# Residual x kept in one place on chip, scans and opening of a perceiver layer in another order

### Which function is being tuned?

```python
# x: (16, 64, 1024) f32; ctx: (16, 1601, 256) f32; causal mask: of ctx only the first 64 rows count
def xattn(q, latent_kv):              # 16 heads of 64
    k, v = split(latent_kv @ Wkv_expand.T)
    return softmax(mask(heads(q @ Wq.T) @ heads(k).T / 8)) @ heads(v) @ Wout.T
def attn(x):                          # 16 query heads, one key and value head of 64
    q, k, v = split(x @ w_qkv + b_qkv)
    return softmax(mask(q @ k.T / 8)) @ v @ w_fc + b_fc
def ffn(x):                           # ternary weights in groups of 64, hidden 4096
    h = square(relu(x @ ternary(W_fc).T))
    return rms_norm(h) @ ternary(W_proj).T
x = x + xattn(layernorm(x), ctx)
x = x + attn(layernorm(x))
x = x + ffn(layernorm(x))
```

### What was edited?

x has one place (`xs` at XT + 32768) in which it stays from its first load to the spill before the feed-forward part; the reload from DRAM, the first spill and the return into `xd` are gone, with the semaphores that told of them. GpSimd adds all four quarters of the wide bias as soon as the second set of normalised tiles is made, before its first ternary scaling. The bias and the second and third blocks of self-attention's weights are loaded at other points. In the cross rounds the squares of the scans stand at the start of ScalarE's round; the squares of the context stand after the next weights' high parts, those of the value weights at the end of round 1; the two sums over partitions (`bound_sums`, `take_sums`) stand inside rounds 2 and 7. In the opening the first two tiles of x are followed by the context and the key and value weights, whose projections stand ahead of the third tile's transposes, and the statistics of tiles 2 and 3 stand behind them on VectorE. The row sums of the probabilities are made ahead of the low parts of the output. ScalarE calls Exp once on a dummy before the first round of self-attention.

```diff
@@ -168,13 +169,13 @@
         SUMS = 3 * NB + 1
-        scanned = at("scanned", XT + 32768, [P, SUMS], F32)
-        rowsq = at("rowsq", XT + 32896, [P, NB], F32)
-        rowfield = at("rowfield", XT + 32928, [P, 2], I32)
-        q_scale = at("q_scale", XT + 32960, [P, NB, 2], F32)
-        qkv_scale = at("qkv_scale", XT + 33024, [P, 2], F32)
-        rowexpo = at("rowexpo", XT + 33056, [P, 1], I32)
-        junk = at("junk", XT + 36864, [P, KD, P], F32)
+        scanned = at("scanned", CX + 16384, [P, SUMS], F32)
+        rowsq = at("rowsq", CX + 16512, [P, NB], F32)
+        rowfield = at("rowfield", CX + 16544, [P, 2], I32)
+        q_scale = at("q_scale", CX + 16576, [P, NB, 2], F32)
+        qkv_scale = at("qkv_scale", CX + 16640, [P, 2], F32)
+        rowexpo = at("rowexpo", CX + 16672, [P, 1], I32)
+        junk = at("junk", SCR + 16384, [P, KD, P], F32)
         largest = at("largest", CONST + 3840, [P, 4], F32)
@@ -184,8 +185,7 @@
-        xs = at("xs", SCR, [P, TT, D], F32)
-        xd = at("xd", XT, [P, TT, D], F32)
+        xs = at("xs", XT + 32768, [P, TT, D], F32)
@@ -204,7 +204,7 @@
         ct = [at("ct_hi", CX, [P, KC, T], F32R), at("ct_lo", CX + 8192, [P, KC, T], F32R)]
-        bias_wide = at("bias_wide", CX, [P, D], F32)
+        bias_wide = at("bias_wide", WB + 16384, [P, D], F32)
         swt = [at("swt_hi", CX + 4096, [P, KD, P], F16), at("swt_lo", CX + 8192, [P, KD, P], F16)]
@@ -361,8 +360,7 @@
             def add_bias(j):
-                pool.wait_ge(x_pair[j], 32)
-                part = xd[:, :, cols(j, WIDE)]
+                part = xs[:, :, cols(j, WIDE)]
                 nc.gpsimd.tensor_tensor(part, part, bias_wide[:, cols(j, WIDE)].unsqueeze(1)
@@ -375,23 +373,14 @@
-            for b in range(2, NB):
-                if b > 2:
-                    scale_ternary(b - 3, (b + 1) % 2)
-            scale_ternary(NB - 3, 1)
-            scale_ternary(NB - 2, 0)
+            pool.wait_ge(xn_ready, 2 * TT)
             pool.wait_ge(bias_wide_in, 16)
-            add_bias(0)
-            add_bias(1)
-            scale_ternary(NB - 1, 1)
-            add_bias(2)
-            scale_ternary(NB, 0)
-            scale_ternary(NB + 1, 1)
-            add_bias(3)
-            for c in range(NB + 2, READY - 1):
+            for j in range(4):
+                add_bias(j)
+            for c in range(READY - 1):
                 scale_ternary(c, c % 2)
             pool.wait_ge(ow_split, NB)
-            normalise(2, xd)
+            normalise(2, xs)
@@ -550,28 +539,30 @@
             project(0, [k_[:, 1] for k_ in kvt], ct, range(KC), KC)
-            tile_transposes(0, 2)
-            tile_transposes(0, 3)
             project(1, [k_[:, 0] for k_ in kvt], ct, range(KC), KC)
...
             weight_group(0)
-            weight_group(1)
-            half = groups_made()
+            spare_group([wnat[:, 4 + m, :] for m in range(4)])
+            tile_transposes(0, 2)
+            tile_transposes(0, 3)
+            wait_groups(groups_made())
+            pe.wait_ge(v_ready, 1)
+            project(0, wt[0], xt, range(2), KD, (0,))
             tile_transposes(0, 4)
-            wait_groups(half)
-            pe.wait_ge(v_ready, 1)
-            project(0, wt[0], xt, range(3), KD, (0,))
+            project(0, wt[0], xt, (2, 3), KD, (0,))
             tile_transposes(0, 5)
-            project(0, wt[0], xt, range(3, 5), KD, (0,))
+            project(0, wt[0], xt, (4, 5), KD, (0,))
             tile_transposes(0, 6)
-            project(0, wt[0], xt, range(5, 7), KD, (0,))
+            project(0, wt[0], xt, (6,), KD, (0,))
             tile_transposes(0, 7)
+            tiles = groups_made()
             project(0, wt[0], xt, (7,), KD, (0,))
+            wait_groups(tiles)
+            project(0, wt[0], xt, range(4), KD, (1,))
             weight_rows_scaled(1)
...
             weight_group(1)
-            wait_norm()
-            project(0, wt[0], xt, range(KD), KD, (1,))
+            project(0, wt[0], xt, range(4, KD), KD, (1,))
@@ -588,6 +579,8 @@
                 q(2)
+                if t in (2, NB - 1):
+                    bound_sums(2 if t == 2 else 3, 1 if t == 2 else 2)
                 if attend:
@@ -623,11 +616,8 @@
             cross_round(1, 1, False)
-            bound_sums(2, 1)
             for t in range(2, NB):
                 cross_round(t, t % 2, True)
-                if t == NB - 2:
-                    bound_sums(3, 2)
@@ -905,12 +895,14 @@
             def load_tile(i):
...
-            for i in range(4):
+            for i in range(2):
                 load_tile(i)
...
             load_w(kvnat[:, 1, :], rows_of(wkv, NB), kvnat_in)
+            for i in range(2, 4):
+                load_tile(i)
             load_w(flat, rows_of(wq, 0), wnat_in)
@@ -942,30 +934,14 @@
-            def back(dst, src, j):
-                sp.dma_start(dst[:, :, cols(j, WIDE)], src[:, :, cols(j, WIDE)]).then_inc(x_pair[j], 16)
-
-            for t in range(4):
-                load_wout(t)
-
-            sp.wait_ge(o_hi, 2 * NB)
-            back(xs, x_rows, 0)
-            load_wout(4)
-            for j in range(1, 4):
-                back(xs, x_rows, j)
-            for t in range(5, NB):
+            for t in range(NB):
                 load_wout(t)
...
             load_w(wnat[:, :, :], cols_of(wqkv, 0), wnat_in)
-            sp.wait_ge(x_added, 1)
-            sp.dma_start(spill, xs[:, :, :]).then_inc(x_spilled, 16)
             sp.wait_ge(w_split, 2)
...
-
-            sp.wait_ge(k_ready, NB + 1)
-            sp.dma_start(kT[HD:P, :], kT[0:HD, :]).then_inc(kdup_in, 16)
             sp.dma_start(bias_wide[:, :], bfc.partition_broadcast(P)).then_inc(bias_wide_in, 16)
@@ -1011,12 +987,15 @@
-            sp.wait_ge(x_spilled, 16)
+            load_w_block(2)
+            sp.wait_ge(k_ready, NB + 1)
+            sp.dma_start(kT[HD:P, :], kT[0:HD, :]).then_inc(kdup_in, 16)
             load_out_block(0)
...
             for t in range(2, NB):
-                load_w_block(t)
+                if t > 2:
+                    load_w_block(t)
                 load_wf(t)
@@ -1027,12 +1006,7 @@
-            sp.wait_ge(q_ready, 2 * NB)
-            sp.wait_ge(x_spilled, 16)
-            for j in range(4):
-                back(xd, spill, j)
-                if j == 0:
-                    load_out_block(4)
+            load_out_block(4)
             load_wf(NB + 1)
@@ -1053,7 +1027,7 @@
             sp.wait_ge(x_added, 2)
-            sp.dma_start(spill, xd[:, :, :]).then_inc(x_spilled, 16)
+            sp.dma_start(spill, xs[:, :, :]).then_inc(x_spilled, 16)
             keep_ternary(READY - 2)
@@ -1133,8 +1107,8 @@
-            def weight_high(u, g):
-                round_high(wt[u][0][:, 4 * g:4 * g + 4, :], (4, P), w_hi)
+            def weight_high(u, g, in_spare=False):
+                round_high(wt[u][0][:, 4 * g:4 * g + 4, :], (4, P), w_hi, in_spare)
@@ -1196,18 +1170,19 @@
             deviations(0, 0)
-            deviations(0, 1)
             norm(0, range(2))
...
             weight_row_squares(0)
-            deviations(0, 2)
+            deviations(0, 1)
             take_projection(0, vT, v_ready)
-            norm(0, (2, 3))
             weight_rows_up(0)
             weight_high(0, 0)
-            weight_high(0, 1)
+            weight_high(0, 1, True)
+            norm(0, (2, 3))
+            deviations(0, 2)
+            take_projection(1, kT, k_ready)
             norm(0, (4,))
@@ -1217,13 +1192,16 @@
             weight_high(1, 1)
-            take_projection(1, kT, k_ready)
...
             def cross_round(t, u, attend):
                 kv_weight_high()
+                if t in (2, NB - 1):
+                    banks.skip(1)
+                for i in scans_in(t):
+                    scan_square(i)
                 if attend:
@@ -1233,10 +1211,6 @@
                     out_high(0, t - 2)
-                else:
-                    row_squares(ctxnat, 0)
-                    act.wait_ge(wv_in, 16)
-                    row_squares(wvnat, NB)
                 if t < NB - 1:
@@ -1244,14 +1218,15 @@
                     out_weight_high(0)
+                if not attend:
+                    row_squares(ctxnat, 0)
+                    act.wait_ge(wv_in, 16)
                 take_projection(u, qT, q_ready, q_scale[:, t, 1:2])
-                for i in scans_in(t):
-                    scan_square(i)
                 take_projection(1 - u, kT, k_ready)
...
                 take_projection(u, vT, v_ready)
-                if t in (1, NB - 2):
-                    banks.skip(1)
+                if not attend:
+                    row_squares(wvnat, NB)
@@ -1347,12 +1322,12 @@
             norm_by_quarters(1)
+            nc.scalar.activation(spent[:, :], ones[:, :], ACT.Exp)
             natural_high(1, 2 * NB + 1)
...
             act.wait_ge(proj_done, proj.now())
-            act.wait_ge(x_spilled, 16)
             for n in range(HALVES):
@@ -1507,7 +1482,9 @@
```

(90 more changed lines are left out.)

### What does the profiler show before the change?

One profiled execution on the slowest core, in us unless ns is written; L12 is line 12 of the kernel. 1 busy time (PEld: TensorE's weight loads), 2 busy tenths in 40 slices (PEclk: granted clock), 3 DMA queues, 4 the chain that ended last, 5 costly groups with the idle time before them and its releaser, 6 DMA issues.

```text
span 1030.3 us, 20788 instructions
## 1 busy us (share of the span) xinstructions
PE 990.6 (96%) x8826; PEld 703.9 (68%) x8826; DVE 687.4 (67%) x1141; ACT 523.2 (51%) x911; POOL 263.5 (26%) x136
## 2 busy tenths in 40 slices
PE   7879999999999999989999999999999999999998
PEld 6546666688996545568887444444446999999997
DVE  7534554554465499886997999999987665565601
ACT  3566566541123445542224877877799434444410
POOL 2100000000011011124323566566566222222200
PEclk9989999999999999999999999999999999999999
DMA  8423432016114532326415333332443645636431
GB/s 276 140 92 132 152 121 94 22 62 205 42 42 184 154 93 83 119 77 215 123 53 227 121 123 114 111 133 93 133 133 124 214 154 168 195 131 207 153 110 45
DMA packets 76156, 133.21 MB, mean 129 GB/s; under 512 B 5984, under 2 KB 44896, under 8 KB 75808
## 3 DMA queue, kind: packets, MB, share of 16 engines
q1 hardware_dynamic: 76064, 131.88, 38.9%
HBM read 102.24 MB, written 29.36 MB: 128 GB/s over the span
## 4 chain that ended last, share of the span: by engine, by line
PE 79%; DVE 8%; ACT 7%; issue 3%; DMA 2%; SPq 1%; POOL 0%; DVEq 0%; POOLq 0%
PE pj L865 22%; PE pj L814 21%; PE pj L451 15%; PE pj L641 10%; PE tr L418 6%; ACT scan L1182 3%; PE sc L528 2%; PE sc L505 2%; DMA ctxnat<-in_ctx 1%; DVE wb L1710 1%; DVE gsum L1707 1%; DMA wnat<-in_L_attn_w_qkv 1%; DVE xd L1761 1%; PE sc L438 1%; ACT qT L1119 1%
## 5 line engine op out<-in xcount | busy, mean ns | idle before, releaser
L865 PE MATMUL pj<-ternP,hsplit 128*128 128x256 bf16 x2048 | 228.1, 273 | 0.0
L374 POOL TENSOR_TENSOR wb<-wb,gscale 128x1024 bf16<-128x1024 bf16 x64 | 124.1, 1938 | 374.8 <-DVE wb L1712 374.8
L865 PEld LDWEIGHTS pj<-ternP,hsplit 128*128 128x128 f16 x2048 | 199.2, 98 | 22.6
L641 PE MATMUL pj<-owt,ot_hi 128*128 128x256 f16 x1024 | 172.0, 275 | 3.5 <-DVE xd L1761 3.3
L814 PE MATMUL pj<-xf_hi,ternP 128*128 128x512 f16 x512 | 154.9, 379 | 0.0
L814 PE MATMUL pj<-xf_lo,ternP 128*128 128x512 f16 x512 | 154.9, 379 | 0.0
L451 PE MATMUL pj<-xt_hi,wboth 128*128 128x512 f16 x512 | 148.6, 384 | 3.8 <-ACT kT L1119 2.3
L641 PE MATMUL pj<-owt,ot_lo 128*128 128x256 f16 x512 | 140.6, 275 | 0.0
L1293 ACT ACTIVATE turned<-tr,up 128x128 bf16<-128x128 bf16 x256 | 69.3, 382 | 98.1 <-PE tr L418 98.1
L641 PEld LDWEIGHTS pj<-owt,ot_hi 128*128 128x128 f16 x1024 | 99.9, 99 | 16.4 <-DVE xd L1761 3.2
L1707 DVE TENSOR_REDUCE gsum<-wb 128x16 f32<-128x1024 bf16 x64 | 77.6, 1212 | 47.1 <-ACT wb L1278 46.9
(11 more groups left out here) (170 smaller groups left out, 1383.3 us busy)
## 6 DMA issues: line engine op xcount, KB each, us to landing
wf<-in_L_ffn_W_fc SPq DMA_DIRECT2D x32, 512.0 KB, 4.0
ternary_kept<-turned SPq DMA_DIRECT2D x64, 256.0 KB, 2.0
ternP<-ternary_kept SPq DMA_DIRECT2D x64, 256.0 KB, 2.9
wf<-in_L_ffn_W_proj SPq DMA_DIRECT2D x32, 512.0 KB, 4.8
scan<-in_L_attn_w_qkv SPq DMA_DIRECT2D x9, 512.0 KB, 4.6
xs<-in_x SPq DMA_DIRECT2D x8, 512.0 KB, 10.1
wnat<-in_L_xattn_Wq SPq DMA_DIRECT2D x8, 512.0 KB, 6.4
scan<-in_L_xattn_Wout SPq DMA_DIRECT2D x8, 512.0 KB, 5.5
```

What stands on the lines that cost most here:

```text
L374: nc.gpsimd.tensor_tensor(part, part, gscale[u][:, :].unsqueeze(2).to_broadcast([P, GR, GROUP]), ALU.mult).then_inc(tern_ready, 1)
L641: last = nc.tensor.matmul(part, ot[op][:, k, i * P:(i + 1) * P], owt[pair][:, :, wp, k, :], start=(k == 0 and op == wp and i % 2 == 0), st ...
L865: last = nc.tensor.matmul(pj[s][n][:, (i % 2) * WIDE:(i % 2 + 1) * WIDE], hsplit[:, blk, part, i * P:(i + 1) * P], ternP[c // 2 % 2][:, :, ...
```

### How long did it take before?

| what | value |
| --- | --- |
| profiled execution | 1032.42 us, span 1030.3 us |
| PE busy | 990.6 us (96%) |
| DVE busy | 687.4 us (67%) |
| ACT busy | 523.2 us (51%) |
| POOL busy | 263.5 us (26%) |
| DMA | 133.21 MB moved, mean 129 GB/s |
| GpSimd's bias adds (L366), 128x2048 f32 | 4, mean 4516 ns, between 458 and 535 us |
| 560.00 to 1030.00 us | PE busy 467.07 of 470.00 us |

### Did it help?

New time over old: 0.978, so faster.

The changed kernel took 1010.0 us (median of 4 runs, 1009.14 to 1011.27) against 1032.37 us (1032.08 to 1034.31) of the kernel before on the same chip: a ratio of 0.978, 95% interval 0.9763 to 0.9797, 22.4 us faster. It lies in the forecast range, 4.5 us under the forecast time.

A forecast was written before the change was run, and what follows sets the result against it. TensorE was taken to bound the kernel, the gain being its waits before 560 us. Terms of 2.5, 7.5, 4.5, 2 and 3.5 us sum to 20, taken as 18: 1014.5 us predicted, range 1007 to 1023.

The forecast's parts named there:

- Cross rounds: Cross-attention: squares and scans on ScalarE no longer hold back queries and keys; net 7.5 us in the first round, 4.5 us later.
- The two new waits: Cross rounds: one batch of squares back in front of the queries, about 2 us; value sums and squares might delay round 2.
- Bias adds: Second output projection: GpSimd's adds stall VectorE; moved to about 336 to 356 us, with the earlier row sums 3.5 us.
- the strongest way to a slower kernel: Start of self-attention: 18 us of bias adds stall VectorE, the ternary chain runs late, round 2 is delayed: 1036 us; slower 0.03.
- Start of self-attention: Start of self-attention: weights come earlier without the spill and the Exp table is loaded ahead; 2 us gained.
- Opening: Opening: context lands about 3.3 us earlier with two tiles of x fewer ahead; later tiles still need statistics, so 2.5 us.
- a discount of 2 for waits that reappear: Whole kernel: the terms' sum of 20 us was taken as 18 us, for waits that reappear.

### Why the forecast of direction and size held, and which of its terms missed

**The main cause.** The kernel is bound by TensorE, and the change took waits of TensorE away, most of all in cross-attention: 11.0 of the 22.9 us by which the profiled span fell were won between the first cross round and the seventh, 7.0 between the last scores and the first feed-forward product, 4.1 at the start of self-attention, 1.1 just before the last scores; the opening lost 0.3. 15.3 us were idle time and 7.6 us matmuls at half clock, as TensorE's busy time fell from 990.6 to 983.0 us for the same 8826 matmuls.

**Cross rounds: forecast 12 us, found 11.0.** I had said that ScalarE's squares and scans stand in front of what TensorE needs next. With both batches of row squares alone put back, the changed kernel took 1014.7 instead of 1010.0 us, TensorE waited 6.2 us for the next query weights and the clock from 50 to 80 us was 0.89; with the scans alone put back between queries and keys it took 1016.5 us, a middle round 22.4 instead of 21.65 us, and the way from round 2's scores to round 7's 114.7 instead of 109.9 us (113.8 before). By the trace the first round gave 7.1 us and the later ones 3.9, where 7.5 and 4.5 were forecast. The two new waits were there as well: 2.3 us for the queries in round 1, forecast as 2, and 0.9 us lost in round 2.

**Bias adds: forecast 3.5 us together with the row sums, found 8.1.** The row sums' share is 1.1 us, read from the trace alone: before the last scores TensorE had waited 2.1 us for a low part of the output; that wait is gone, and one of 1.1 us for the queries stands in its place. The mechanism was right: an add of 4.5 us on GpSimd holds an instruction of VectorE until it ends (4.43 us for 128x4 numbers, 4.21 us for a low part that otherwise takes 1.28). The second of these holds in the kernel before:

```profile
508.01 4.53 POOL L366 TENSOR_TENSOR xd<-xd,bias_wide 128x2048 f32<-128x2048 f32 x1
```

```profile
509.41 4.21 DVE L1479 SCALAR_TENSOR_TENSOR owt<-onat,powers,owt 128x1024 f16<-128x1024 f32 x1
```

The adds started at 456.7, 473.0, 484.3 and 508.0 us and the last ended at 512.5, not at 535; the last two made the long holds. The term was mis-sized, as I priced it by half of TensorE's 6.8 us of idle time. In this stage VectorE's own chain was the limit (from 475.5 to 538.5 us it never waited longer than 0.15 us), so what counts is the sum of the holds, 4.3 and 2.9 us, each less its usual length: the time by which the changed kernel is ahead jumps by just these two, from 16.0 to 20.3 and to 23.2 us, at the additions of the products that follow. With only the adds put back in the output projection, and x still resident, the same additions fell behind by the same two steps (0.4, 4.6, 7.6 us) and the kernel took 1019.7 us. So it was not the traffic of x. The Trainium skill, "SBUF — State Buffer", section "Who interferes with whom", says that a VectorE instruction with two SBUF inputs, or in a mode with two ports, and a GpSimd instruction that reads SBUF exclude each other, and the later one waits for the whole of the other. The traces agree for the held instructions with two SBUF inputs (4.21, 4.02, 3.17 us), and the statistics, which read one, keep their 1.41 us for four beside an add. The instruction of 4.43 us reads one tile, and whether it ran in a mode with two ports no trace shows.

**Where the adds went.** I had placed them at 336 to 356 us. They ran from 310 to 329, right behind the last normalised tile, while TensorE worked on products that were ready. That place was not foreseen, and it was luck. It matters: with the spill put back, the bias adds that wait for it ran from 334 to 355 us, held three VectorE instructions by 7.2 us, and the kernel took 1018.0 us; with the third block of self-attention's weights nearly as late but the adds early it took 1009.1 us. It is the mechanism that I had named as the strongest way to a slower kernel; it was real, but the schedule avoided it. What it still costs is small: one low part of 4.89 us at 320 us, and a TensorE wait of 1.0 us for the copy of the keys, which is issued behind the block of weights that this low part holds up. The wait is gone where the adds stand later, and also where the copy is issued ahead of that block.

**Start of self-attention: forecast 2 us, found 4.1.** Without the spill the third block of weights lands earlier, but that alone is worth little: with only this block late by 7.6 us the kernel took 1009.1 us. Before, measured from the end of TensorE's first half products, the exponential came 2.9 us later than in that run (19.5 against 16.6 us): 1.5 us for the block and 1.28 us for Exp's table load. TensorE's waits from 334.5 to 372 us in the kernel before:

```profile
PE sc L528 <- DVE sm L1612: 2.3, 1, 2.3
PE sc L505 <- ACT qT L1121: 1.1, 1, 1.1
```

Both are gone, and so is the clock of 0.66 from 365 to 370 us behind the first, which cost 1.7 us; less the new wait of 1.0 us for the keys this gives the 4.1. The clock is what the forecast left out. The early call of Exp was not tried by itself, so its share is read from the trace, not shown.

**Opening: forecast 2.5 us, found none.** That was the wrong step. I took the earlier landing of the context, 3.3 us, as a gain, less 0.8 us for the tiles of x behind it. The context did land 3.4 us earlier and its first transpose began 2.6 us earlier, but the statistics of tiles 2 and 3 had used that very wait on VectorE. Moved behind the context (they began at 17.52 us, though the tiles had landed by 14.92) they delayed the second pair of tiles by 8.3 us and the third by 6.6, and TensorE waited 3.2 us for low parts of x and 1.6 us for a tile. First scores: 50.5 us before, 50.8 after, 51.1 with the old opening put back alone (1011.2 us).

**The sum.** 18 us were forecast, after a discount of 2 for waits that reappear; 22.4 came. The opening's missing 2.8 us used up the discount and more, and the two terms that were too small, the adds with the row sums by 4.6 us and self-attention's start by 2.1, outweigh it. So the errors of the parts go both ways and in part cancel: that the sum fell within the range owes something to this. The experiments' losses add up to more than the gain (9.7, 4.7, 6.5 and 8.0 us), since the adds and the spill each did harm that they had not done before.

### What carries over to other kernels?

A wide GpSimd instruction can hold the VectorE instruction that it meets until it ends, up to 4.3 us here, and a tiny one as well; instructions that read one tile, as the statistics, were mostly not held. Put such work where VectorE's next result isn't awaited, and make its inputs resident early enough that it can go there. On an engine with a fixed program order, put work that nobody waits for (scans, squares) into that engine's own wait, just before an instruction whose input comes late; look first which other engine used the wait that you shorten, as the opening shows. Price a wait of TensorE with the half-speed matmuls behind it: here they were a third of the gain.

### What did the runs show of the hardware that was not expected?

The clock after one and the same wait is not always the same. In round 1 TensorE waits 2.3 us for the queries, and the stage from 60 to 76 us read as follows in the changed kernel and then in the one with the spill put back, whose code there is the same:

```profile
60.00:76.00 16.00, 13.47 (x125) 9.03 (x123) 4.85 (x9) 12.45 (x44) 0.00 (x0) 1.00 0.11 33
```

```profile
60.00:76.00 16.00, 13.65 (x117) 9.65 (x119) 3.99 (x5) 10.99 (x40) 0.00 (x0) 0.89 0.10 33
```

The granted clock was 1.00 in four profiles with that code and 0.89 in the fifth, where round 2 came 1.4 us later relative to round 1. A wait of 2.9 us in the output projection before was followed by a clock of 0.73 from 490 to 495 us. The Trainium skill, "TensorE: Matmul & The Clock Gate", section "What's actually happening", calls the throttled clock the default, from which activity releases the engine; that the clock falls behind an idle stretch, the traces agree. So differences of about a microsecond between these kernels can be the clock's chance.

Small instructions are held like large ones: a product of 128x1 numbers took 3.17 us beside an add, where 0.16 is usual. Even in the changed kernel a shift of 128x4 numbers takes 1.68 us beside a 1.90 us ternary scaling of GpSimd.
